# Rotation products on GpSimd without a stored negative, their last step on VectorE, and GpSimd's query norm held until the walk

## The chip, the cores and the metric

The kernel runs on one core of one Trainium2 chip. The metric is the time of one launch in microseconds (us); lower is better. TensorE is called PE in the profile, VectorE DVE, ScalarE ACT, GpSimd POOL; SP issues the DMAs.

## The reference, cut to what matters

The kernel computes three residual layers on x (4 x 128 tokens x 128 features): a masked cross attention over 2048 keys, a recurrent layer, and a small feed-forward layer. The change lies in the recurrent layer alone. Its core, for 16 heads with 16 features each, and per token a phasor (c, s), a decay and a key k, a query Q, two values v and a gate beta:

```python
det = (1.0 + ah) ** 2 + wh ** 2            # ah, wh: half of dt * alpha, dt * omega
c = (1.0 - ah ** 2 - wh ** 2) / det
s = 2.0 * wh / det
...
cbar, sbar = (mag2 * jnp.cos(theta), mag2 * jnp.sin(theta))     # theta = arctan2(s, c)
...
Q = Q / (jnp.linalg.norm(Q, axis=-1, keepdims=True) + 1e-06)
...
def step(S, inp):
    ct, st, kt, vt, bt = inp
    S0, S1 = (S[:, :, 0], S[:, :, 1])
    Sd = stack([ct * S0 + st * S1, -st * S0 + ct * S1])     # rotate and fade
    pred = jnp.einsum('bhsd,bhd->bhs', Sd, kt)
    Sn = Sd + bt * (vt - pred) * kt
    return (Sn, Sn)
```

The kernel does not rotate the state at each step. It takes the running product of all unit phasors up to each token (the total rotation), turns the values by it before the recurrence and turns what is read from the state back after it. What is left of the recurrence has only the decay in it.

## The kernel before, in words

All 128 partitions are lanes: 4 sequences x 16 heads x 2 parts of the state. A row of 128 numbers in a lane is one number per token. The 128 tokens are cut into 32 chunks of 4 (C = 4, NC = 32). Every engine has its own list of instructions, written out by hand in this order, and engines wait for each other by semaphores. The recurrent layer has these stages, which the steps of the prediction follow:

1. VectorE and ScalarE work out the gates and from them the unit phasor of every token (L1400 to L1455). VectorE writes it to a tile of k_split in three rows: minus the sine, the cosine, the sine. Each write raises `phasors_done`; GpSimd waits for 3 of them.
2. GpSimd forms the running product of phasors, a scan. `twist` (L698) is one complex multiplication of two rows of numbers: one instruction for the four real products (L701, 128 elements), one subtraction that gives both the real and the imaginary part (L704), which is possible because minus the sine is stored beside the sine, and `negate_im` (L709), which writes the new minus sine. Three such rounds run inside the chunks of four, a copy (L720) takes the totals of the 32 chunks, five rounds scan over these, and a last step (L731 twice, L735) multiplies each token by the total of all chunks before it. L735 raises `prefix_done`: its output is `turned`, the cosine and sine of the total rotation.
3. In the meantime VectorE works out decays, key couplings, and removes the coupling of keys inside a chunk, `eliminate(0, OWN)` (L1500, L1504), then fills the bank of decayed keys (L1523, three instructions). Then it waits for `prefix_done`, turns the values (L1526 to L1531), eliminates one more row, and starts the walk.
4. The walk (L1540, L1544, L1546, L1550) goes over the 32 chunks one after the other; each of its instructions waits for the one before it. After chunks 8, 15, 22 and 28 GpSimd is released to do the retrieval of that group (L475 to L489); VectorE does the last four chunks itself. Between the scan and its first group GpSimd works out the query norm (L738 to L761), with one piece by ScalarE in its middle (L1025, L1027), and ends with the factors `turn_cos` and `turn_sin`, which VectorE needs after the walk.
5. PE reads the lanes out, group norm, gate, output projection and the feed-forward layer follow.

Before the walk VectorE also waits for `key_lanes_copied` 4, raised by ScalarE's copies L1021.

## Time and profile before

| | |
|---|---|
| time, median of 3 runs | 226.85 us (226.57 to 227.19) |
| the profiled execution's own time | 227.15 us |
| its span in the trace | 225.4 us |
| busy: PE, DVE, ACT, POOL | 165.2, 154.3, 93.9, 89.0 us |
| attention ends, recurrent layer starts | about 108 us into the span |
| phasors handed to GpSimd | 139.3 us |
| rotation ready, values turned | 158.1 us |
| the walk | 162.3 to 200.5 us |

The span is the traced part of one execution; 1.75 us of that execution's time lie around it. All positions are microseconds from the start of the span. The totals of busy time say little here, because each stage is bound by another engine; PE for example is nearly idle from 146 to 190 us. So the stages are read one by one, from the chain that ended last and from the rows of the two engines that meet in each stage.

### The profile page before, as it was taken

The numbers are of one execution on the slowest core, as the hardware profiler recorded it, in microseconds if no ns is written. First come the engines' busy times: TensorE is split into PE (matmuls) and PEld (weight loads), VectorE is DVE, ScalarE is ACT, GpSimd is POOL, SyncE is SP. The second block draws the span as 40 slices with busy tenths as digits, with TensorE's granted clock in tenths as the row PEclk, the third lists the DMA queues.
The fourth block names the chain that finished last, engine by engine and source line by source line (L and its number), as shares of the span: only waits on it lengthen the run. The fifth ranks groups of instructions, "written<-read, shape, count | busy, mean of one in ns | idle before, by whom it ended". The sixth has DMA issues, their size and how long they took to land.

```text
span 225.4 us, 5452 instructions
## 1 busy us (share of the span) xinstructions
PE 165.2 (73%) x2125; PEld 103.0 (46%) x2125; DVE 154.3 (68%) x512; ACT 93.9 (42%) x147; POOL 89.0 (40%) x181
## 2 busy tenths in 40 slices
PE   7699799938979989978798988935051005997992
PEld 2343334422445445435546988811050003686871
DVE  4849764504656756101689789998888888898664
ACT  3465468723445554744435996602360000000221
POOL 5492999202021120200101002889725888881000
PEclk9999999995899999999999799985555555799999
DMA  5901101551032000057000000000000000000001
GB/s 150 358 27 54 36 3 31 74 71 18 5 70 31 3 1 4 0 134 243 5 3 4 4 3 3 3 0 0 0 1 0 0 0 0 0 4 1 3 0 47
DMA packets 8510, 7.86 MB, mean 35 GB/s; under 512 B 1392, under 2 KB 7584, under 8 KB 8480
## 3 DMA queue, kind: packets, MB, share of 16 engines
q1 hardware_dynamic: 8192, 7.38, 13.2%
q8 instruction: 19, 0.31, 0.6%
q10 hardware_dynamic: 288, 0.08, 0.1%
q14 instruction: 11, 0.09, 0.1%
HBM read 4.98 MB, written 0.26 MB: 23 GB/s over the span
## 4 chain that ended last, share of the span: by engine, by line
PE 37%; DVE 29%; issue 10%; ACT 9%; POOL 7%; DMA 4%; SPq 1%; DVEq 0%; ACTq 0%
PE SB L1790 6%; PE OT L1810 6%; DVE dot_terms L1540 5%; PE SA L1713 4%; DVE terms L1546 4%; PE SB L1787 4%; DVE k_stack L1550 4%; PE SA L1765 3%; DVE k_stack L1544 3%; DMA q_stack<-m_t 2%; POOL k_split L701 2%; DMA ctx_sb<-in_ctx_t 2%; PE SB L1654 2%; DVE k_stack L1350 2%; PE MI L1654 2%
## 5 line engine op out<-in xcount | busy, mean ns | idle before, releaser
L1128 DVE CUSTOM_DVE_ANT_0 junk<-SA,mask_neg 128x512 bf16<-128x512 f32 x58 | 37.8, 689 | 31.2 <-PE SA L1713 31.1
L875 ACT ACTIVATE probs<-SB 128x1024 f32<-128x1024 f32 x32 | 32.8, 1025 | 28.8 <-PE SB L1790 28.8
L1765 PE MATMUL SA<-id_sb 128*128 128x256 bf16 x198 | 26.1, 293 | 19.2 <-DVE k_stack L1550 18.8
L1765 PEld LDWEIGHTS SA<-id_sb 128*128 128x128 bf16 x198 | 20.6, 106 | 23.4 <-DVE k_stack L1550 19.1
L1810 PE MATMUL OT<-probs,v_ones 128*9 128x128 f32 x512 | 20.8, 282 | 0.6 <-ACT probs L875 0.6
L1790 PE MATMUL SB<-neg_id,mask_bf 128*128 128x512 bf16 x64 | 19.8, 391 | 0.0
L639 POOL TENSOR_SCALAR no_key<-head_maxima 128x8 f32<-128x8 f32 x6 | 1.5, 250 | 41.0 <-DVE head_maxima L1128 40.9
L1787 PE MATMUL SB<-q_stack,k_stack 51*128 51x128 bf16 x256 | 12.9, 221 | 6.1 <-DMA q_stack<-m_t 3.3
L1810 PEld LDWEIGHTS OT<-probs,v_ones 128*9 128x9 f32 x512 | 11.0, 91 | 8.6 <-issue 6.0
L1787 PEld LDWEIGHTS SB<-q_stack,k_stack 51*128 51x128 bf16 x256 | 7.4, 95 | 15.0 <-issue 8.3
L1039 ACT ACTIVATE probs<-SA 128x88 f32<-128x88 f32 x1 | 0.2, 245 | 33.1 <-PE SA L2109 33.1
L1713 PE MATMUL SA<-k_stack,q_stack 48*128 48x512 bf16 x58 | 13.0, 401 | 1.0 <-DVE head_maxima L1128 0.9
L2097 PE MATMUL SA<-w_out_sb,ctx_sb 128*128 128x128 f32 x16 | 3.8, 431 | 11.0 <-ACT w_eff L1036 11.0
L1540 DVE TENSOR_TENSOR dot_terms<-k_stack 128x68 f32<-128x68 f32 x32 | 10.2, 320 | 1.2
L701 POOL TENSOR_TENSOR k_split<-k_split 128x128 f32<-128x128 f32 x8 | 4.7, 585 | 15.9 <-DVE k_split L1453 15.3
L475 POOL TENSOR_TENSOR k_stack<-k_stack 128x112 f32<-128x112 f32 (+2 forms) x10 | 6.5, 679 | 8.2 <-DVE k_stack L1550 7.7
L1546 DVE TENSOR_TENSOR terms<-k_stack 128x80 f32<-128x80 f32 x32 | 8.7, 272 | 1.1
L2097 PEld LDWEIGHTS SA<-w_out_sb,ctx_sb 128*128 128x128 f32 x16 | 3.5, 330 | 11.3 <-ACT w_eff L1036 11.3
L2007 PE MATMUL SB<-ctx_sb,k_f 128*32 128x128 f32 x256 | 7.2, 273 | 1.7 <-DVE q_stack L1437 1.7
L1550 DVE TENSOR_REDUCE k_stack<-terms 128x16 f32<-128x80 f32 x32 | 7.6, 238 | 1.1
L1713 PEld LDWEIGHTS SA<-k_stack,q_stack 48*128 48x128 bf16 x58 | 3.2, 93 | 11.2 <-issue 4.4
L1544 DVE TENSOR_REDUCE k_stack<-dot_terms 128x4 f32<-128x68 f32 x32 | 7.2, 225 | 1.1
(378 smaller groups left out, 374.9 us busy)
## 6 DMA issues: line engine op xcount, KB each, us to landing
k_stack<-k_split SPq DMA_DIRECT2D x24, 64.0 KB
mask_sb<-in_mask SPq DMA_DIRECT2D x1, 768.0 KB, 6.3
ctx_sb<-in_ctx_t SPq DMA_DIRECT2D x1, 768.0 KB, 7.3
q_stack<-q_split SPq DMA_DIRECT2D x12, 48.0 KB
k_f<-in_w_qry SPq DMA_DIRECT2D x1, 512.0 KB, 3.8
x_sb<-in_x SPq DMA_DIRECT2D x1, 256.0 KB, 2.9
ctx_sb<-in_ctx_t SPq DMA_DIRECT2D x1, 256.0 KB, 4.7
mask_sb<-in_mask SPq DMA_DIRECT2D x1, 256.0 KB, 4.7
```

The source lines that it names most:

```text
L701: run(G.tensor_tensor(m, by_parts(src), by.rearrange("p a (o t) -> p a o t", o=1) .to_broadcast([P, 2, 2, n]), ALU.mult))
L875: nc.scalar.activation(probs[:, n % 3, :, :], SB[n % 2][:, :, :].rearrange("p a (c s) -> p (a c) s", c=4), ACT.Exp, scale=SCALE).then_inc( ...
L1128: nc.vector.tensor_tensor_reduce(junk[:, n % 2, :], score_bank(PAIRS * b + p, e), mask_neg[:, b, :], 1.0, -3.0e38, ALU.add, ALU.max, head_ ...
L1540: run(V.tensor_tensor(dot_terms[:, :, :], bank[:, :, SLOT * c].rearrange("p (o d) -> p o d", o=1) .to_broadcast([P, C, HD + 1]), kap_t[:, ...
L1544: run(V.tensor_reduce(coef[:, SLOT * c + 1:SLOT * (c + 1)], dot_terms[:, :, :], AX.X, ALU.add))
L1546: run(V.tensor_tensor(terms[:, :, :], bank[:, 0:HD, SLOT * c:SLOT * (c + 1)], coef[:, SLOT * c:SLOT * (c + 1)].rearrange("p (o j) -> p o j ...
L1550: last = V.tensor_reduce(bank[:, 0:HD, SLOT * (c + 1)], terms[:, :, :], AX.X, ALU.add)
L1713: MM(score_bank(pair_no, e), q_pair[rows_, p, S * b:S * (b + 1)], k_pair[b][rows_, p, :], start=True, stop=True).then_inc(score_done, 1)
L1765: MM(SA[1][:, 0:2 * P], id_half[:, 0:P], id_half[:, :], start=True, stop=True)
L1787: MM(SB[n % 2][:, e, S * i:S * (i + 1)], k_pair[b][rows_, p, P * t:P * (t + 1)], q_pair[rows_, p, S * b:S * (b + 1)], start=(i == 0), stop ...
L1790: last = MM(SB[n % 2][:, e, :], mask_bf[:, b, P * t:P * (t + 1)], neg_id4[:, :, :].rearrange("p a s -> p (a s)"), start=False, stop=True, ...
L1810: last = MM(OT[32 * j:32 * j + DH + 1, S * g:S * (g + 1)], v_ones[:, b, t, h, :], probs[:, (n - 1) % 3, 4 * e + i, :], start=(t == 0 and g ...
```

## The change

It has four parts.

- `twist` now keeps two rows (cosine, sine). It makes the four products with one instruction, and then the real part by a subtraction and the imaginary part by an addition, both 128x32 and with no wait between them. `negate_im` is gone; VectorE writes two phasor rows and the waits are for 2.
- The last step of the scan (two 256-element products, then one 256-element subtraction) leaves GpSimd. VectorE does it behind the bank's copies: two 256-element products and two 128-element sums.
- GpSimd waits for `prefix_done` 4 before its query norm. VectorE raises that after the second `eliminate`, right before the walk.
- On VectorE's way to the phasor, `half_alpha_dt` and its square stand before the wait for ScalarE's sigmoid instead of behind it.

```diff
@@ twist, the scan and the query norm on GpSimd
                 m = twisted[:, 0:4 * n].rearrange("p (a c t) -> p a c t", a=2, c=2)
-                run(G.tensor_tensor(m, by_parts(src), by.rearrange("p a (o t) -> p a o t", o=1)
-                                    .to_broadcast([P, 2, 2, n]), ALU.mult))
+                run(G.tensor_tensor(m, src.rearrange("p (o c) t -> p o c t", o=1).to_broadcast([P, 2, 2, n]),
+                                    by.rearrange("p a (o t) -> p a o t", o=1).to_broadcast([P, 2, 2, n]), ALU.mult))
                 settle()
-                run(G.tensor_tensor(dst[:, 1:3, :], m[:, 1, :, :], m[:, 0, :, :], ALU.subtract))
+                run(G.tensor_tensor(dst[:, 0, :], m[:, 0, 0, :], m[:, 1, 1, :], ALU.subtract))
+                run(G.tensor_tensor(dst[:, 1, :], m[:, 0, 1, :], m[:, 1, 0, :], ALU.add))
                 settle()
-            def negate_im(dst):
-                run(G.tensor_scalar(dst[:, 0, :], dst[:, 2, :], -1.0, 0.0, ALU.mult, ALU.add))
-                settle()
...
-            before = totals[r % 2][:, 0:2, pad - 1:pad - 1 + NC].rearrange("p a (c o) -> p a c o", o=1)
-            m = twisted.rearrange("p (a d c j) -> p a d c j", a=2, d=2, j=C)
-            for d in range(2):
-                run(G.tensor_tensor(m[:, :, d, :, :], phasor_c[:, d:d + 2, :, :], before.to_broadcast([P, 2, NC, C]),
-                                    ALU.mult))
-            settle()
-            m = twisted.rearrange("p (a d t) -> p a d t", a=2, d=2)
-            G.tensor_tensor(turned, m[:, 1, :, :], m[:, 0, :, :], ALU.subtract).then_inc(prefix_done, 1)
+            pool.nop().then_inc(prefix_done, 1)
...
             pool.wait_ge(rq_done, 1)
-
+            pool.wait_ge(prefix_done, 4)
             product("pool_tmp", "query_sumsq", "query_rroot")
@@ the phasor on VectorE
+            b_ = run(V.scalar_tensor_tensor(t("half_alpha_dt"), t("dt"), 0.5, softplus[:, 0, :], ALU.mult, ALU.mult))
+            need(b_)
+            tt(t("a_sq"), t("half_alpha_dt"), t("half_alpha_dt"), ALU.mult)
             dve.wait_ge(gates_sigmoid, 1)
-            run(V.scalar_tensor_tensor(t("half_alpha_dt"), t("dt"), 0.5, softplus[:, 0, :], ALU.mult, ALU.mult))
             a = run(V.scalar_tensor_tensor(t("half_omega_dt"), sig_om[:, :], col("freq"), t("dt"), ALU.mult, ALU.mult))
             need(a)
-            tt(t("a_sq"), t("half_alpha_dt"), t("half_alpha_dt"), ALU.mult)
...
-            V.tensor_tensor(phasor[:, 1, :], t("t4"), t("t8"), ALU.mult).then_inc(phasors_done, 1)
-            for slot, twice in ((2, 2.0), (0, -2.0)):
-                V.scalar_tensor_tensor(phasor[:, slot, :], t("half_omega_dt"), twice, t("t8"), ALU.mult, ALU.mult)\
-                    .then_inc(phasors_done, 1)
+            V.tensor_tensor(phasor[:, 0, :], t("t4"), t("t8"), ALU.mult).then_inc(phasors_done, 1)
+            V.scalar_tensor_tensor(phasor[:, 1, :], t("half_omega_dt"), 2.0, t("t8"), ALU.mult, ALU.mult)\
+                .then_inc(phasors_done, 1)
@@ the last step on VectorE, behind the bank's copies
             dve.wait_ge(prefix_done, 1)
+            for d in range(2):
+                a = run(V.tensor_tensor(mixed[:, :, d, :, :], phasor_c,
+                                        earlier[:, d:d + 1].to_broadcast([P, 2, NC, C]), ALU.mult))
+            need(a)
+            mixed = twisted.rearrange("p (a d t) -> p a d t", a=2, d=2)
+            V.tensor_tensor(cosp, mixed[:, 0, 0, :], mixed[:, 1, 1, :], ALU.subtract).then_inc(prefix_done, 1)
+            V.tensor_tensor(sinp, mixed[:, 1, 0, :], mixed[:, 0, 1, :], ALU.add).then_inc(prefix_done, 1)
+            dve.wait_ge(prefix_done, 3)
...
             eliminate(HD, HD + 1)
+            dve.nop().then_inc(prefix_done, 1)
             dve.wait_ge(key_lanes_copied, 4)
```

How it stands on the engines' lists. On GpSimd, the last round of the scan and what follows it, before (k_split holds the phasors, their totals and the scratch, q_stack and probs the rows of the query norm):

```order
L701 TENSOR_TENSOR k_split<-k_split 128x128 [waits pool_done]
L704 TENSOR_TENSOR k_split<-k_split 128x2x32 [waits pool_done]
L709 TENSOR_SCALAR k_split<-k_split 128x32 [waits pool_done]
L731 TENSOR_TENSOR k_split<-k_split 128x2x128 [waits pool_done]
L731 TENSOR_TENSOR k_split<-k_split 128x2x128
L735 TENSOR_TENSOR k_split<-k_split 128x256 [waits pool_done]
L738 TENSOR_TENSOR probs<-q_stack 128x128 [waits rq_done]
```

The same place on GpSimd in the changed kernel:

```order
L698 TENSOR_TENSOR k_split<-k_split 128x128 [waits pool_done]
L701 TENSOR_TENSOR k_split<-k_split 128x32 [waits pool_done]
L702 TENSOR_TENSOR k_split<-k_split 128x32
L721 TENSOR_TENSOR probs<-q_stack 128x128 [waits pool_done,prefix_done,rq_done]
L721 TENSOR_TENSOR probs<-probs,q_stack 128x128 [waits pool_done]
```

The three big instructions are gone, each round has one wait less, and the norm has a new one.

On VectorE, between the bank's copies and the second elimination, before (v_ones holds the values, k_stack the bank and the keys):

```order
L1523 TENSOR_TENSOR k_stack<-k_stack,q_stack 128x16x32
L1526 TENSOR_TENSOR probs<-v_ones,k_split 128x128 [waits prefix_done]
L1527 SCALAR_TENSOR_TENSOR probs<-v_ones,vec_sb,k_split 128x128
L1371 TENSOR_TENSOR probs<-probs 128x128 [waits dve_post]
L1531 TENSOR_TENSOR k_stack<-probs 128x128 [waits dve_post]
```

The same place on VectorE in the changed kernel:

```order
L1506 TENSOR_TENSOR k_stack<-k_stack,q_stack 128x16x32
L1513 TENSOR_TENSOR k_split<-k_split 128x2x128 [waits prefix_done]
L1513 TENSOR_TENSOR k_split<-k_split 128x2x128
L1517 TENSOR_TENSOR k_split<-k_split 128x128 [waits dve_post]
L1518 TENSOR_TENSOR k_split<-k_split 128x128
L1520 TENSOR_TENSOR probs<-v_ones,k_split 128x128 [waits prefix_done]
L1521 SCALAR_TENSOR_TENSOR probs<-v_ones,vec_sb,k_split 128x128
L1354 TENSOR_TENSOR probs<-probs 128x128 [waits dve_post]
L1525 TENSOR_TENSOR k_stack<-probs 128x128 [waits dve_post]
```

Four instructions have come in between the copies and the turned values; nothing else moves there.

## Rows read from the trace of the kernel before

**Rows 1.** The page's first line.
```profile
span 225.4 us, 5452 instructions
```

**Rows 2.** Chain that ended last, 100 to 226 us: start, length, what.
```profile
154.49 2.79 POOL k_split L731 x2
157.34 0.73 POOL k_split L735
```

**Rows 3.** Timeline of VectorE, 128 to 165 us: start, busy, engine, line, operation, shapes.
```profile
130.22 0.29 DVE L1405 SCALAR_TENSOR_TENSOR q_stack<-q_stack,v_ones 128x128 f32<-128x128 f32 x1 [0.84 <-ACT sig_om L981]
130.43 0.35 DVE L1406 SCALAR_TENSOR_TENSOR q_stack<-sig_om,vec_sb,q_stack 128x128 f32<-128x128 f32 x1
130.81 0.82 DVE L1371 TENSOR_TENSOR q_stack<-q_stack 128x128 f32<-128x128 f32 x3
...
138.22 0.29 DVE L1371 TENSOR_TENSOR probs<-q_stack,probs 128x128 f32<-128x128 f32 x1
138.54 0.29 DVE L1451 TENSOR_TENSOR k_split<-probs 128x128 f32<-128x128 f32 x1
138.76 0.48 DVE L1453 SCALAR_TENSOR_TENSOR k_split<-q_stack,probs 128x128 f32<-128x128 f32 x2
```

**Rows 4.** Timeline of ScalarE, 120 to 200 us; in brackets idle time before.
```profile
134.39 0.31 ACT L991 ACTIVATE q_stack<-q_stack 128x128 f32<-128x128 f32 x1 [0.37 <-DVE q_stack L1427]
...
154.61 0.60 ACT L1021 ACTIVATE k_stack<-SB 128x512 f32<-128x512 f32 x1 [1.11 <-PE SB L2086]
```

**Rows 5.** Groups of GpSimd, 139.3 to 154.45 us: shapes, count, busy us, mean ns, idle.
```profile
L701 POOL TENSOR_TENSOR k_split<-k_split 128x128 f32<-128x128 f32 x8 | 4.7, 585 | 15.9 <-DVE k_split L1453 15.3
L704 POOL TENSOR_TENSOR k_split<-k_split 128x64 f32<-128x64 f32 x8 | 3.9, 490 | 0.6
L709 POOL TENSOR_SCALAR k_split<-k_split 128x32 f32<-128x32 f32 x8 | 3.9, 482 | 0.7
```

**Rows 6.** Timeline of GpSimd, 128 to 172 us.
```profile
139.33 0.63 POOL L701 TENSOR_TENSOR k_split<-k_split 128x128 f32<-128x128 f32 x1 [15.29 <-DVE k_split L1453]
...
153.33 1.08 POOL L709 TENSOR_SCALAR k_split<-k_split 128x32 f32<-128x32 f32 x1
...
158.03 0.46 POOL L738 TENSOR_TENSOR probs<-q_stack 128x128 f32<-128x128 f32 x1
...
164.57 0.46 POOL L761 TENSOR_TENSOR probs<-probs,k_split 128x128 f32<-128x128 f32 x1
171.71 0.70 POOL L475 TENSOR_TENSOR k_stack<-k_stack 128x128 f32<-128x128 f32 x1 [6.68 <-DVE k_stack L1550]
```

**Rows 7.** Timeline of VectorE, 128 to 165 us, around the hand-over of the rotation.
```profile
128.63 0.43 DVE L1371 TENSOR_TENSOR v_ones<-v_ones 128x256 f32<-128x256 f32 x1 [0.59 <-ACT v_ones L978]
...
150.00 0.67 DVE L1504 TENSOR_TENSOR k_stack<-k_stack 128x256 f32<-128x256 f32 x1
...
153.31 2.08 DVE L1523 TENSOR_TENSOR k_stack<-k_stack 128x512 f32<-128x512 f32 x2
155.28 1.50 DVE L1523 TENSOR_TENSOR k_stack<-k_stack,q_stack 128x512 f32<-128x512 f32 x1
158.10 0.52 DVE L1526 TENSOR_TENSOR probs<-v_ones,k_split 128x128 f32<-128x128 f32 x1 [1.32 <-POOL k_split L735]
...
160.12 0.64 DVE L1500 TENSOR_TENSOR k_stack<-k_stack 128x32 f32<-128x32 f32 x3
```

**Rows 8.** Timeline of VectorE, 162 to 204 us: first instructions of walk steps.
```profile
162.30 0.34 DVE L1540 TENSOR_TENSOR dot_terms<-k_stack 128x68 f32<-128x68 f32 x1
...
164.60 0.56 DVE L1540 TENSOR_TENSOR dot_terms<-k_stack 128x68 f32<-128x68 f32 x1
...
166.01 0.28 DVE L1540 TENSOR_TENSOR dot_terms<-k_stack 128x68 f32<-128x68 f32 x1
...
171.60 0.28 DVE L1540 TENSOR_TENSOR dot_terms<-k_stack 128x68 f32<-128x68 f32 x1
...
180.35 0.28 DVE L1540 TENSOR_TENSOR dot_terms<-k_stack 128x68 f32<-128x68 f32 x1
```

More of the change, by code:

```diff
@@ L222, in perceiver_kernel @@
         turned = pair(ks_flat, 1)
-        three = lambda v: v.rearrange("p (a t) -> p a t", a=3)
-        phasor = three(ks_flat[:, 4 * S:7 * S])
+        pair_rows = lambda v: v.rearrange("p (a t) -> p a t", a=2)
+        phasor = pair_rows(ks_flat[:, 4 * S:6 * S])
         phasor_c = phasor.rearrange("p a (c j) -> p a c j", j=C)
         pad = NC // 2
-        totals = [three(ks_flat[:, lo:lo + 3 * (pad + NC)]) for lo in (0, 20 * S)]
+        totals = [pair_rows(ks_flat[:, lo:lo + 2 * (pad + NC)]) for lo in (0, 20 * S)]
         twisted = ks_flat[:, 16 * S:20 * S]
@@ L458, in perceiver_kernel @@
         key_sums = SB[0][:, 0, 0:S]
-        def by_parts(v):
-            return bass.AP(v.tensor, v.offset, [v.ap[0], [v.ap[1][0], 2], [v.ap[1][0], 2], *v.ap[2:]])
         DVE_CHUNKS = 4
@@ L700, in twist @@
                 m = twisted[:, 0:4 * n].rearrange("p (a c t) -> p a c t", a=2, c=2)
-                run(G.tensor_tensor(m, by_parts(src), by.rearrange("p a (o t) -> p a o t", o=1)
-                                    .to_broadcast([P, 2, 2, n]), ALU.mult))
+                run(G.tensor_tensor(m, src.rearrange("p (o c) t -> p o c t", o=1).to_broadcast([P, 2, 2, n]),
+                                    by.rearrange("p a (o t) -> p a o t", o=1).to_broadcast([P, 2, 2, n]), ALU.mult))
                 settle()
-                run(G.tensor_tensor(dst[:, 1:3, :], m[:, 1, :, :], m[:, 0, :, :], ALU.subtract))
-                settle()
-            def negate_im(dst):
-                run(G.tensor_scalar(dst[:, 0, :], dst[:, 2, :], -1.0, 0.0, ALU.mult, ALU.add))
+                run(G.tensor_tensor(dst[:, 0, :], m[:, 0, 0, :], m[:, 1, 1, :], ALU.subtract))
+                run(G.tensor_tensor(dst[:, 1, :], m[:, 0, 1, :], m[:, 1, 0, :], ALU.add))
                 settle()
             for w in totals:
-                run(G.memset(w[:, :, 0:pad], 0.0))
-                settle()
-                run(G.memset(w[:, 1, 0:pad], 1.0))
-            pool.wait_ge(phasors_done, 3)
+                run(G.memset(w[:, 1, 0:pad], 0.0))
+                run(G.memset(w[:, 0, 0:pad], 1.0))
+            pool.wait_ge(phasors_done, 2)
             for j in range(1, C):
-                twist(phasor_c[:, :, :, j], phasor_c[:, :, :, j], phasor_c[:, 0:2, :, j - 1], NC)
-                negate_im(phasor_c[:, :, :, j])
+                twist(phasor_c[:, :, :, j], phasor_c[:, :, :, j], phasor_c[:, :, :, j - 1], NC)
             run(G.tensor_copy(totals[0][:, :, pad:], phasor_c[:, :, :, C - 1]))
@@ L724, in _ @@
                 X, Y = totals[r % 2], totals[1 - r % 2]
[L725 to L726 removed]
+                twist(Y[:, :, pad:], X[:, :, pad:], X[:, :, pad - off:pad - off + NC], NC)
                 off, r = 2 * off, r + 1
[L728 to L735 removed]
+            pool.nop().then_inc(prefix_done, 1)
             def product(dst, x0, x1_):
@@ L1525, in _ @@
             dve.wait_ge(prefix_done, 1)
+            scanned = totals[(NC - 1).bit_length() % 2]
+            earlier = scanned[:, :, pad - 1:pad - 1 + NC].rearrange("p a (c o) -> p a c o", o=1)
+            mixed = twisted.rearrange("p (a d c j) -> p a d c j", a=2, d=2, j=C)
+            for d in range(2):
[6 more added lines that the diff above has]
+            dve.wait_ge(prefix_done, 3)
             run(V.tensor_tensor(t("v_cos"), v_own[:, :], cosp, ALU.mult))
@@ L2079, in _ @@
             last.then_inc(lanes_summed, 1)
-            pe.wait_ge(phasors_done, 3)
+            pe.wait_ge(phasors_done, 2)
             for i, z in enumerate((OT, MI)):
```

3 lines of the change are left out of this document (removed).

## The prediction

> **What bounds the kernel now.** I read the page first, then the chain that ended last, then the timelines of the engines that meet where the chain changes engine. The span is 225.4 us [rows 1]; the execution took 227.15, and the median of the runs is 226.85, so I work out a difference in the span and take it from 226.85. In the stretch that the change touches, the chain runs over VectorE to the phasors, then over GpSimd's scan and its last step [rows 2], back to VectorE, which turns the values, and then along the walk to its end. GpSimd starts 0.09 us after VectorE's last phasor row [rows 3, 6] and VectorE waits 1.32 us for GpSimd's last instruction [rows 7].
>
> But the chain hides how near the second path is. VectorE is busy almost without a pause from 139.2 us until its last bank copy ends at 155.28 + 1.50 = 156.78 [rows 7], while the scan without its last step was over at 153.33 + 1.08 = 154.41 [rows 6]. So the scan itself is already hidden; only its last step, 154.49 to 158.06 [rows 2], stands out. Faster rounds alone would be worth at most the 1.32 us of that wait.
>
> **Way to the phasors.** `half_alpha_dt` and its square leave the path behind the sigmoid: the first opens L1406 0.21 us earlier (130.43 - 130.22), the second is one of three in 0.82 us, some 0.2 us [rows 3]. That is 0.4 us on VectorE. The next link is ScalarE's logarithm L991, which had waited only 0.37 us behind its own earlier work [rows 4], so 0.37 us is what passes on. One of the two L1453 instructions goes: the pair takes 0.48, one such 0.29 (L1405), so 0.19 [rows 3]. Together 0.56 us, for VectorE's whole later list and for GpSimd, which starts at 139.33 - 0.56 = 138.77. At least 0.19 if the sigmoid part yields nothing.
>
> **The rounds on GpSimd.** Before, eight rounds and a copy take 139.33 to 154.41, 15.08 us [rows 6]. A 128x32 two-input instruction isn't in the trace on GpSimd. From 128 to 64 elements the mean falls from 585 to 490 ns [rows 5], so 32 elements would be about 440: 0.05 less than L704, 0.04 less than the L709 that it replaces, and one wait of 0.08 us between instructions (154.49 - 154.41) is gone. That is 0.17 x 8 = 1.4 us; the scan ends near 138.77 + 15.08 - 1.4 = 152.5. Bound on the other side: 16 small instructions at the 585 of a big one, (0.585 x 3 + 0.16) x 8 + 0.7 = 16.0 us, ends at 154.8. VectorE doesn't ask for the result before 155.8 (below), so at either end the rounds are worth nothing by themselves.
>
> **The last bank copy.** It took 1.50 us against a spacing of 0.99 us for the first two ((155.28 - 153.31) / 2) and 1.10 for one of them to its end [rows 7]; L731 was running on GpSimd beside it [rows 2]. With GpSimd idle from 152.5 I take 1.10, a gain of 0.40 us; none if the third copy's own layout costs it. It then ends at 156.78 - 0.56 - 0.40 = 155.8.
>
> **The last step on VectorE.** The 1.32 us wait [rows 7] goes, and four instructions come. A 256-element product takes 0.43 us with GpSimd quiet (128.63) [rows 7], a 128-element one 0.29, and independent neighbours overlap by about 0.08 (0.29 against the start-to-start 0.21 of 130.22 and 130.43) [rows 3]. So 0.35 + 0.43, then 0.21 + 0.29, and two waits for the own result of about 0.04 (138.22 to 138.54 is 0.32 for 0.29): 1.36 us. The nearest dear row is a 256-element instruction of single strided elements, 0.67 us [rows 7]; with two of these it is 1.9 us. The operands here lie side by side except for one repeated over four neighbours, so I stay at 1.36. The values are then turned at 155.8 + 1.36 = 157.2 instead of 158.10: the stretch gives 0.9 us.
>
> **The query norm held.** Before, the norm ran 158.03 to 165.03 [rows 6], beside the turning of the values. Four dependent instructions there took 158.10 to 160.12, 2.02 us [rows 7]; with a quiet GpSimd they are 0.21 + 3 x 0.33 = 1.20 (the spacings above). Gain 0.82 us, at worst nothing. The second elimination has small instructions and I count its gain against the added semaphore instruction before the walk: nothing together. The walk starts near 162.30 - 0.92 - 0.82 = 160.55.
>
> What it costs: the norm now lies wholly under the walk. Quiet steps take (171.60 - 166.01) / 5 = 1.12 us. With GpSimd busy, from 171.60 to 180.35, seven steps take 1.25: 0.13 more each. The first three steps, 162.30 to 166.01, took 3.71, 0.36 above quiet, since half of the norm was still running [rows 8]. All of it, 7 us less a pause for ScalarE of some 0.8, covers 5 to 6 steps: 0.7 us, or 0.35 more than before.
>
> Queued behind the held norm on GpSimd are ScalarE's reciprocal, its table load, sigmoids and the scaled terms, and GpSimd's retrieval groups. None is late: the norm ends near 160.55 + 7 + 0.3 = 167.9, and its first group is released with chunk 8, 9.4 us and some after the walk's start, near 170.3. It idled 6.68 us before that group [rows 6]; over 2 us are left. The last L1021 copy, for which the walk also waits, ends at 155.2 [rows 4], 5 us early.
>
> The Trainium skill (SBUF — State Buffer, Who interferes with whom) speaks against this part: a VectorE instruction with two SBUF inputs and a GpSimd instruction that reads SBUF exclude each other for the whole of the one that issued first. The 1.08 us of a 128x32 instruction at 153.33 beside a bank copy, against a mean of 482 ns [rows 5, 6], looks like it. Taken at its word it would give the first rival's time; the walk's own rows show much less.
>
> **Sum.** -0.56 (phasors) - 0.40 (copy) - 1.32 (wait) + 1.36 (last step) - 0.82 (values) + 0.35 (walk) = -1.4 us. 227.15 becomes 225.75 for the profiled execution, and the median 226.85 becomes 225.4.
>
> **Rival 1, the walk pays a full exclusion: no change.** Two instructions of each step have two SBUF inputs. If each that meets the norm (0.46 us each, nearly back to back) waits half of it out, 0.2 us times 11 is 2.2, or 1.85 more than before instead of 0.35: 226.9. For it speaks the blocked instruction above. Against it: beside the same density of GpSimd work, steps were 0.13 us longer, not 0.4 [rows 8].
>
> **Rival 2, slower.** The walk meets the norm at its worst row each time: L1540 at 164.60 took 0.56 where 0.28 is usual, and GpSimd's L761 was running to 165.03 [rows 6, 8]. Eleven such waits are 3.1 us, 2.7 more than before, against gains of 1.75 elsewhere: 227.8. It decides from 0.19 us per two-input instruction on (2.1 us over eleven, with the 0.36 paid before). The rows show 0.07.
>
> **Rival 3, the last step is dear and the neighbours don't speed up.** The last step at 1.9, the copy still 1.50, the values 0.4 instead of 0.8 better: -1.4 + 0.54 + 0.40 + 0.42 = 0, 226.8. Each has a row for it, but all three together are unlikely. Two of the three give -0.5.
>
> **How the numbers follow.** Forecast 0.74, its own range 224.7 (walk pays nothing extra, elimination gains 0.2, no cost for the semaphore) to 226.1. Rival 1 0.10, rival 3 0.08, rival 2 0.06, 0.02 left for the unforeseen. 0.3% is 0.7 us, about what a measurement tells from no change, so the border is 226.17. Faster: the forecast, and a part of rival 3: 0.77. Same: rivals 1 and 3 and the forecast's edge: 0.16. Slower: 0.07. The range 224.6 to 226.8 takes in the forecast, rival 3 and half of rival 1.
>
> **What would show it.** GpSimd's first product starts near 138.8 and its scan ends between 152 and 154.8, before VectorE's last copy ends; if VectorE then waits for GpSimd, the rounds were mis-sized. The third copy takes 1.1. The two 256-element products take about 0.43 and the walk starts 1.7 us earlier. GpSimd's norm starts at the walk, and the first six steps take 7.4 us against 6.7 quiet; GpSimd still idles over 1.5 us before its first group. From the walk's eighth chunk to the end all lengths are as before. The prediction is wrong if the first steps take over 8 us, or if the stretch from the phasors to the walk is not at least 1 us shorter.

## The result, and the profile after

The changed kernel took 224.12 us in the median of its four executions (223.43 to 227.58), the kernel before 226.71 in four (226.54 to 227.19). The ratio is 0.987, 95% interval 0.983 to 0.991. That is 2.6 us less, where 1.4 less had been forecast and the range ended at 224.6: the direction was right, the time was outside. Medians and ranges in this document hold all executions, while ratios and their intervals leave out those more than 1.5% above the fastest of their kernel, so that the two can point different ways. The executions of both kernels scatter far more than the first ones of before showed; this is the heart of what follows.

The first line of the page of the changed kernel answers to [rows 1]:

```profile
span 222.8 us, 5454 instructions
```

The span is 2.6 us shorter too. To see where, I cut each trace at three events: ScalarE's sigmoid of omega (the last thing before the changed stretch), the first instruction of the walk, and VectorE's sum behind it (L1561 before, L1556 after). ScalarE's timeline of the kernel before, then of the changed one:

```profile
129.84 0.28 ACT L981 ACTIVATE sig_om<-SA 128x128 f32<-128x128 f32 x1
```
```profile
128.52 0.28 ACT L964 ACTIVATE sig_om<-SA 128x128 f32<-128x128 f32 x1
```

The sum behind the walk, before and changed:

```profile
204.25 1.23 DVE L1561 TENSOR_REDUCE probs<-k_stack 128x40 f32<-128x640 f32 x1
```
```profile
201.71 1.23 DVE L1556 TENSOR_REDUCE probs<-k_stack 128x40 f32<-128x640 f32 x1
```

This is the surprise: 1.32 us are won before the first changed instruction matters. VectorE's timeline of the changed kernel from the phasors to the walk answers to [rows 3, 7, 8]:

```profile
137.07 0.28 DVE L1436 SCALAR_TENSOR_TENSOR k_split<-q_stack,probs 128x128 f32<-128x128 f32 x1
...
149.50 0.57 DVE L1057 TENSOR_TENSOR q_stack<-q_stack,probs 128x128 f32<-128x128 f32 x1 [0.31 <-DVE k_stack L1487]
...
151.62 2.09 DVE L1506 TENSOR_TENSOR k_stack<-k_stack 128x512 f32<-128x512 f32 x2
153.60 1.11 DVE L1506 TENSOR_TENSOR k_stack<-k_stack,q_stack 128x512 f32<-128x512 f32 x1
154.58 0.77 DVE L1513 TENSOR_TENSOR k_split<-k_split 128x256 f32<-128x256 f32 x2
155.38 0.29 DVE L1517 TENSOR_TENSOR k_split<-k_split 128x128 f32<-128x128 f32 x1
...
155.91 0.29 DVE L1520 TENSOR_TENSOR probs<-v_ones,k_split 128x128 f32<-128x128 f32 x1
...
157.15 0.44 DVE L1483 TENSOR_TENSOR k_stack<-k_stack 128x32 f32<-128x32 f32 x3
...
159.21 0.57 DVE L1535 TENSOR_TENSOR dot_terms<-k_stack 128x68 f32<-128x68 f32 x1 [0.21 <-DVE k_stack L1487]
```

L1057 is the first instruction behind the elimination inside the chunks. In the kernel before it is L1074, on VectorE's timeline:

```profile
150.99 0.29 DVE L1074 TENSOR_TENSOR q_stack<-q_stack,probs 128x128 f32<-128x128 f32 x1 [0.31 <-DVE k_stack L1504]
```

The third copy takes 1.11 us instead of 1.50, no wait is left ahead of the rotation (it was 1.32), the two 256-element products take 0.77 together, and the values are turned in 1.24 us (155.91 to 157.15) instead of 2.02. GpSimd's timeline of the changed kernel:

```profile
137.44 0.63 POOL L698 TENSOR_TENSOR k_split<-k_split 128x128 f32<-128x128 f32 x1 [16.03 <-DVE k_split L1436]
...
144.88 1.04 POOL L702 TENSOR_TENSOR k_split<-k_split 128x32 f32<-128x32 f32 x1
...
150.21 0.30 POOL L702 TENSOR_TENSOR k_split<-k_split 128x32 f32<-128x32 f32 x1
159.20 0.45 POOL L721 TENSOR_TENSOR probs<-q_stack 128x128 f32<-128x128 f32 x1 [8.69 <-DVEq L1528]
...
165.85 0.45 POOL L744 TENSOR_TENSOR probs<-probs,k_split 128x128 f32<-128x128 f32 x1
169.06 1.99 POOL L472 TENSOR_TENSOR k_stack<-k_stack 128x128 f32<-128x128 f32 x3 [2.76 <-DVE k_stack L1545]
```

The scan is over at 150.5, 4.1 us before VectorE wants it; the norm starts with the walk, and 2.76 us are left of GpSimd's 6.68 us of idling before its first group.

The stretches of all thirteen traces, as differences of the starts of the named instructions (the column "behind it" ends with the span), and beside them the median time of all executions, with their number, and that of the kernel before from the same chip at the same time:

```
kernel              sigmoid at   to the walk   walk   behind it   time         before
before                129.84        32.46      41.95    21.15     226.71 (4)
changed               128.52        30.69      42.50    21.09     224.12 (4)   226.71 (4)
b_nops                128.36        32.43      41.93    21.08     228.14 (4)   227.66 (17)
a_again               129.64        30.68      42.53    21.15     227.03 (6)   227.66 (17)
a_free_norm           129.62        32.96      41.73    21.09     228.96 (4)   227.66 (17)
a_last_on_pool        129.90        30.39      42.52    21.09     226.20 (10)  227.66 (17)
a_old_order           127.35        31.01      42.52    21.12     225.02 (2)   226.21 (3)
a_old_rounds          130.09        30.72      42.53    21.16     226.04 (2)   226.21 (3)
b_hold                127.57        31.57      42.51    21.15     223.65 (2)   226.21 (3)
b_new_rounds          127.28        31.99      41.75    21.08     224.13 (2)   226.21 (3)
a_last_on_pool_2      126.73        30.42      42.49    22.66     224.68 (6)   227.84 (23)
a_third               125.94        30.67      42.49    22.70     225.64 (12)  227.84 (23)
a_last_late           129.72        30.49      42.54    22.65     226.59 (8)   227.84 (23)
```

The changed kernel is there three times, and its two middle columns agree within 0.04 us; the first moves by 3.7. So in this kernel a difference of 0.1 us can be read from a stretch of two traces, and a difference of 1 us can hardly be read from a handful of times. By its stretches the change is worth -1.77 + 0.55 = -1.2 us in the two middle stretches.

### The profile page after: what moved, and what is told of

Same layout as the page of the kernel before. It is cut to its first block, busy times and chain, and to the rows that moved or that the text cites. A ratio compares the mean times of both kernels' runs of the same rounds, so it can differ in the third digit from the quotient of the medians.

```text
span 222.8 us, 5454 instructions
## 1 busy us (share of the span) xinstructions
PE 163.8 (74%) x2125; PEld 102.5 (46%) x2125; DVE 154.6 (69%) x515; ACT 93.7 (42%) x147; POOL 84.4 (38%) x178
## 4 chain that ended last, share of the span: by engine, by line
PE 37%; DVE 35%; ACT 11%; issue 9%; DMA 4%; SPq 1%; DVEq 0%; ACTq 0%
PE SB L1785 6%; PE OT L1805 5%; DVE dot_terms L1535 5%; DVE terms L1541 4%; PE SB L1782 4%; PE SA L1708 4%; DVE k_stack L1545 4%; PE SA L1760 3%; DVE k_stack L1539 3%; DMA q_stack<-m_t 2%; DVE k_stack L1483 2%; PE SB L1649 2%; DMA ctx_sb<-in_ctx_t 2%; DVE k_stack L1333 2%; PE MI L1649 2%
## 5 line engine op out<-in xcount | busy, mean ns | idle before, releaser
L858 ACT ACTIVATE probs<-SB 128x1024 f32<-128x1024 f32 x32 | 32.8, 1024 | 27.0 <-PE SB L1785 27.0
L1760 PE MATMUL SA<-id_sb 128*128 128x256 bf16 x198 | 25.1, 286 | 15.3 <-DVE k_stack L1545 15.0
L1760 PEld LDWEIGHTS SA<-id_sb 128*128 128x128 bf16 x198 | 20.1, 104 | 19.0 <-DVE k_stack L1545 15.2
L1782 PE MATMUL SB<-q_stack,k_stack 51*128 51x128 bf16 x256 | 13.1, 224 | 3.9 <-DMA q_stack<-m_t 3.3
L1535 DVE TENSOR_TENSOR dot_terms<-k_stack 128x68 f32<-128x68 f32 x32 | 10.7, 334 | 1.3 <-DVE k_stack L1487 0.2
```

What stands on the lines that cost most here:

```text
L858: nc.scalar.activation(probs[:, n % 3, :, :], SB[n % 2][:, :, :].rearrange("p a (c s) -> p (a c) s", c=4), ACT.Exp, scale=SCALE).then_inc( ...
L1535: run(V.tensor_tensor(dot_terms[:, :, :], bank[:, :, SLOT * c].rearrange("p (o d) -> p o d", o=1) .to_broadcast([P, C, HD + 1]), kap_t[:, ...
L1760: MM(SA[1][:, 0:2 * P], id_half[:, 0:P], id_half[:, :], start=True, stop=True)
L1782: MM(SB[n % 2][:, e, S * i:S * (i + 1)], k_pair[b][rows_, p, P * t:P * (t + 1)], q_pair[rows_, p, S * b:S * (b + 1)], start=(i == 0), stop ...
```

## The experiments

### Is the first stretch the change's, or luck?

**a_again**: the changed kernel, unedited.

> The changed kernel once more, in five rounds. Its first trace shows three stretches: up to the start of ScalarE's sigmoid of omega 128.52 us (129.84 before), from there to the walk 30.69 (32.46 before), from the walk's start to VectorE's sum behind it 42.50 (41.95 before). Theory A (the change is worth the 1.2 us of its own stretches, the other 1.3 us of the first stretch are the luck of that execution in the attention stage): the last two stretches repeat within 0.1 us, the first one scatters, and over rounds the difference is 1.2 to 3 us. Theory B (the first stretch is systematically shorter in this program): the first stretch is again near 128.5 and the difference over the rounds again near 2.6 to 3.

Measured: stretches 30.68 and 42.53; the sigmoid at 129.64, 1.1 us later than in the first trace of the same kernel. On this chip 17 executions of the kernel before lay between 223.35 and 230.08 us, and six of this one between 225.72 and 230.10. The medians say 0.6 us less (227.03 against 227.66), the ratio of the comparable executions says more, 1.012 (1.003 to 1.021). Theory A holds in its traces: the middle stretches repeat, the first one doesn't. The times by themselves would have misled in both measurements.

**b_nops**: the kernel before, with empty instructions behind the attention stage.

```diff
-            dve.nop()
+            for _ in range(8):
+                dve.nop()
...
-            pool.nop()
+            for _ in range(4):
+                pool.nop()
             G = nc.gpsimd
```

> The kernel before with 7 more empty instructions on VectorE and 3 on GpSimd behind the attention stage, where both engines wait for the last residual anyway: no work changes, only the program's length. Theory A: stretches 32.46 and 41.95 as before within 0.1, the first stretch up to 129.8 plus or minus 1.5 by luck, time 226.7. Theory B in its form that a few instructions more shift the program: the first stretch shortens by 1 to 1.5 us, time near 225.4.

Measured: 32.43 and 41.93, as before; the sigmoid at 128.36, 1.5 us earlier than before. So the old work also shows the early first stretch. By itself this fits theory B too, as it is another program; with a_again, where one program shows both, luck of the execution is what remains. (In time it took 228.14 us in the median of four, against 227.66.) Where the first stretch parts can be seen in TensorE's timeline around 49 us, its first scores of the second sequence. Before and `a_again`, the late ones:

```profile
49.98 0.40 PE L1787 MATMUL SB<-q_stack,k_stack 51*128 51x128 bf16 x8 [2.76 <-issue]
```
```profile
49.34 0.40 PE L1782 MATMUL SB<-q_stack,k_stack 51*128 51x128 bf16 x8 [2.31 <-issue]
```

The changed kernel's first trace and `b_nops`, the early ones:

```profile
49.09 0.40 PE L1782 MATMUL SB<-q_stack,k_stack 51*128 51x128 bf16 x8 [0.57 <-issue]
```
```profile
48.78 0.40 PE L1789 MATMUL SB<-q_stack,k_stack 51*128 51x128 bf16 x8 [0.51 <-issue]
```

And the same stretches of the kernel before and of b_nops by engine (busy us and instructions of PE, PEld, DVE, ACT, POOL; then the granted clock, DMA share, GB/s):

```profile
25.00:47.00 22.00, 19.10 (x282) 8.56 (x282) 13.52 (x42) 15.07 (x20) 14.80 (x26) 1.00 0.26 43
47.00:63.00 16.00, 11.35 (x124) 4.68 (x125) 7.31 (x23) 5.61 (x8) 1.52 (x8) 0.79 0.19 24
```
```profile
25.00:47.00 22.00, 19.17 (x266) 7.68 (x264) 13.07 (x42) 15.00 (x20) 14.35 (x26) 0.92 0.22 42
47.00:63.00 16.00, 13.31 (x162) 6.60 (x164) 7.79 (x24) 6.69 (x10) 2.87 (x14) 0.89 0.16 35
```

In the late form TensorE waits some 2.5 us at 47 us and then works at a granted clock of 0.79 on average, partly at the lower of its two levels. In the early form part of the time from 25 to 47 us is already at the lower level (0.92) and TensorE arrives later, the wait is nearly gone and the clock behind it is better. Six of the thirteen traces have a wait of 2.3 to 2.8 us there, and in all six the sigmoid is at 129.62 to 130.09. In the other seven the wait is 0.6 us or less and the sigmoid at 125.94 to 128.52.

The granted clock sorts all thirteen traces. In all six late ones it is 1.00 from 25 to 47 us and 0.79 from 47 to 63. In all seven early ones it is 0.92 from 25 to 47; behind that it is 0.89 in three, with the sigmoid at 127.35 to 128.52, and 1.00 in four, with the sigmoid at 125.94 to 127.57. So it is a matter of when in an execution the clock falls to its lower level, and a fall early in the stage goes with an earlier end of it. Whether the clock is the cause or follows from another difference no run separates, and what decides when it falls stays open; the changed instructions come only after it, and both forms appear with the one program.

**a_third**: the changed kernel again, twelve executions beside 23 of before.

> The changed kernel a third time. If the 2.6 us of its first measurement are 1.2 of the change and 1.4 of luck in the attention stage: time 1.2 us below before, within about 1 us; stretches 30.69 and 42.5. If they are the program's: 2.6 again.

Measured: 225.64 us median against 227.84, 2.2 us less; ratio of the comparable executions 0.9925 (0.988 to 0.997), 1.7 us less, give or take 1. The stretches are 30.67 and 42.49. That interval reaches from 0.7 to 2.7 us: the 1.2 of the traces lie inside it, and the 2.6 of the first measurement at its very edge, so the times alone would not have told the two theories apart; the traces do. In the three traces from this chip the part behind the walk is 1.6 us longer, and here too the clock differs. The six microseconds ahead of VectorE's sum, in the changed kernel's first trace and in `a_third`:

```profile
195.71:201.71 6.00, 5.67 (x53) 5.14 (x52) 5.38 (x19) 0.24 (x1) 3.63 (x7) 1.00 0.01 3
```
```profile
193.10:199.10 6.00, 5.67 (x28) 4.95 (x27) 5.38 (x19) 0.24 (x1) 3.63 (x7) 0.50 0.01 3
```

The granted clock is 0.50 to 0.52 there in these three traces, wholly or nearly at the lower level, and 1.00 in the other ten; the stretch behind is 22.65 to 22.70 us in the three and 21.08 to 21.16 in the ten. The walk itself does not lengthen (42.49 to 42.54): it runs on VectorE and GpSimd.

### Part by part

**a_free_norm**: without the hold.

```diff
             pool.wait_ge(rq_done, 1)
-            pool.wait_ge(prefix_done, 4)
...
+            pool.wait_ge(prefix_done, 3)
             G.tensor_tensor(T["turn_cos"][:, :], T["query_gate"][:, :], turned[:, 0, :], ALU.mult)
```

> The changed kernel with the query norm not held: it starts as soon as the scan is over and waits for the rotation only ahead of its last two products. The prediction's account: the norm now runs from about 150.6 to 157.6, beside VectorE's bank copies and last step; the copies and the last step lose 1 to 1.5 us to it (third copy 1.5 instead of 1.1, the turned values 2.0 instead of 1.2 at worst), the walk wins back 0.6 us (41.9 instead of 42.5). Net 0.3 to 0.9 us slower than the changed kernel. Rival: the hold only moves the cost, net within 0.2 us.

Measured: 32.96 to the walk (2.27 more), walk 41.73 (0.77 less): 1.5 us slower than the changed kernel, more than expected, and 0.3 slower than before. VectorE's timeline and GpSimd's, of this kernel:

```profile
153.22 2.31 DVE L1506 TENSOR_TENSOR k_stack<-k_stack 128x512 f32<-128x512 f32 x2
...
157.97 0.56 DVE L1520 TENSOR_TENSOR probs<-v_ones,k_split 128x128 f32<-128x128 f32 x1
...
160.02 0.94 DVE L1483 TENSOR_TENSOR k_stack<-k_stack 128x32 f32<-128x32 f32 x3
```
```profile
153.25 1.32 POOL L721 TENSOR_TENSOR q_stack<-q_stack,probs 128x128 f32<-128x128 f32 x1
```

Moved earlier, the norm collides with everything from 151.6 to 160.8 us. The one at 153.25 takes 1.32 instead of 0.56, and with the pause for ScalarE in its middle its second half still meets the turning of the values. The 2.27 us are 0.50 ahead of the copies, 0.35 in them, 0.10 in the last step, 0.81 in the turning and 0.50 in the second elimination. So in the changed kernel the hold protects all of that, while in the kernel before it could only protect the turning.

**b_hold**: the kernel before with the hold alone.

```diff
             pool.wait_ge(rq_done, 1)
+            pool.wait_ge(prefix_done, 2)
...
             eliminate(HD, HD + 1)
+            dve.nop().then_inc(prefix_done, 1)
```

> The kernel before with the hold alone: the query norm waits until VectorE has done the second elimination. The prediction's account with the sizes now measured: turning of the values 0.8 us shorter, elimination 0.1 shorter, 0.1 for the semaphore, walk 0.55 us longer: sigmoid to walk 31.6 to 31.7, walk 42.5, net 0.3 us faster. Rival (the hold is the main gain, since without it the changed kernel was 1.5 us slower): net 1 us faster or more.

Measured: 31.57 and 42.51, net -0.33. The account held to 0.1 us. The values are turned in 1.23 us, as quickly as in the changed kernel, while the wait for the rotation stays:

```profile
155.85 0.29 DVE L1527 TENSOR_TENSOR probs<-v_ones,k_split 128x128 f32<-128x128 f32 x1 [1.31 <-POOL k_split L735]
...
157.08 0.44 DVE L1501 TENSOR_TENSOR k_stack<-k_stack 128x32 f32<-128x32 f32 x3
```

(Its two executions took 222.75 and 224.56, and a reader of times would have called it the best kernel; its sigmoid was at 127.57.)

**a_last_on_pool** and **a_last_on_pool_2**: the changed kernel with the last step back on GpSimd.

```diff
-            pool.nop().then_inc(prefix_done, 1)
+            for d in range(2):
+                run(G.tensor_tensor(mixed[:, :, d, :, :], phasor_c,
+                                    earlier[:, d:d + 1].to_broadcast([P, 2, NC, C]), ALU.mult))
+            settle()
+            G.tensor_tensor(turned[:, 0, :], mixed[:, 0, 0, :], mixed[:, 1, 1, :], ALU.subtract).then_inc(prefix_done, 1)
+            G.tensor_tensor(turned[:, 1, :], mixed[:, 1, 0, :], mixed[:, 0, 1, :], ALU.add).then_inc(prefix_done, 1)
```

> The changed kernel with the last step of the scan back on GpSimd (two products of 256, two sums of 128), norm still held. The scan ends near 150.6 in the changed kernel's trace, VectorE's third copy at 154.7. GpSimd's last step needs about 3 us beside the copies and would end near 153.8 to 154.5, so VectorE would not wait for it, and its own 1.3 us of last step are saved; against that the third copy is slowed by up to 0.5. Theory A1 (moving the last step to VectorE was a loss once the rounds are short): walk starts 0.7 to 1.2 us earlier than in the changed kernel. Theory A2 (moving it was the gain): walk starts 0.5 us or more later, since the two exclude each other.

> The changed kernel with the last step left on GpSimd, once more and in five rounds: by its stretches it is 1.5 us shorter than before (72.91 against 74.41 from the sigmoid to VectorE's sum behind the walk), the changed kernel 1.2 (73.20). The stretches repeat within 0.05. Over the rounds, since the attention stage scatters by 3 us in every kernel, the difference in time is -1.5 with an uncertainty of about 1 us. If the first stretch were systematic in a program, it would be at 113.2 at ScalarE's xn_t copy again, as in the first look.

Measured: 30.39 and 30.42 to the walk, 0.3 us less than the changed kernel; the walk is the same. GpSimd's and VectorE's timelines of the first of the two:

```profile
151.98 1.29 POOL L721 TENSOR_TENSOR k_split<-k_split 128x256 f32<-128x256 f32 x2
153.35 0.45 POOL L725 TENSOR_TENSOR k_split<-k_split 128x128 f32<-128x128 f32 x1
153.76 0.51 POOL L726 TENSOR_TENSOR k_split<-k_split 128x128 f32<-128x128 f32 x1
```
```profile
152.80 0.62 DVE L1362 TENSOR_TENSOR probs<-v_ones,q_stack 128x128 f32<-128x128 f32 x1
153.46 0.49 DVE L1362 TENSOR_TENSOR probs<-probs 128x128 f32<-128x128 f32 x1
153.87 2.29 DVE L1514 TENSOR_TENSOR k_stack<-k_stack 128x512 f32<-128x512 f32 x2
156.03 1.09 DVE L1514 TENSOR_TENSOR k_stack<-k_stack,q_stack 128x512 f32<-128x512 f32 x1
157.00 0.29 DVE L1517 TENSOR_TENSOR probs<-v_ones,k_split 128x128 f32<-128x128 f32 x1
```

With the shorter rounds GpSimd is done at 154.3, 2.7 us before VectorE asks. VectorE saves 1.3 us (its last step of 1.20, and the turning now begins 0.12 before the end of the third copy) and pays 1.0 us for what GpSimd does beside it: 0.86 in the small instructions ahead of the copies (0.62 instead of 0.29) and 0.16 in the copies. So neither of my two theories had the size: the move was a small loss, 0.3 us, not 0.7 to 1.2. In time the ten executions of `a_last_on_pool` show no clear difference, 226.20 us median against 227.66, ratio 0.996 (0.986 to 1.006); the six of `a_last_on_pool_2` do, 224.68 us against 227.84, ratio 0.988 (0.982 to 0.995). By the stretches it is 1.5 us below before and 0.3 below the changed kernel, and the best that was run.

**a_last_late**: the same, but GpSimd's last step released only at the copies.

```diff
-            tt(t("t4"), t("beta_recip"), t("vp_scale"), ALU.mult)
+            V.tensor_tensor(t("t4"), t("beta_recip"), t("vp_scale"), ALU.mult).then_inc(prefix_done, 1)
...
             settle()
+            pool.wait_ge(prefix_done, 1)
```

> The last step on GpSimd as in the run before, but released only when VectorE comes to its bank copies, so that these four GpSimd instructions meet only the copies. If two-input instructions of the two engines exclude each other for their whole length (the rule weighed in the prediction), copies of 1.0 and GpSimd's 0.65, 0.65, 0.45, 0.5 follow one another: from VectorE's L1065 (2.1 us ahead of the copies) to the turned values 7.3 to 7.6 us, against 6.10 with the last step early and 6.41 in the changed kernel; sigmoid to walk 31.6 to 31.9. If they share: 5.2 and 29.5.

Measured: 6.64 us from L1066 to the start of the turning (150.27 to 156.91) and 30.49 to the walk. Both lie between the two forecasts, the first nearer to exclusion (7.3) than to sharing (5.2), the second in the middle. GpSimd, then VectorE:

```profile
152.61 2.62 POOL L722 TENSOR_TENSOR k_split<-k_split 128x256 f32<-128x256 f32 x2 [0.36 <-DVE probs L1511]
155.30 1.16 POOL L726 TENSOR_TENSOR k_split<-k_split 128x128 f32<-128x128 f32 x1
```
```profile
150.27 0.42 DVE L1066 TENSOR_TENSOR q_stack<-q_stack,probs 128x128 f32<-128x128 f32 x1 [0.31 <-DVE k_stack L1496]
...
152.38 2.47 DVE L1515 TENSOR_TENSOR k_stack<-k_stack 128x512 f32<-128x512 f32 x2
154.69 1.48 DVE L1515 TENSOR_TENSOR k_stack<-k_stack,q_stack 128x512 f32<-128x512 f32 x1
156.91 0.29 DVE L1518 TENSOR_TENSOR probs<-v_ones,k_split 128x128 f32<-128x128 f32 x1 [0.74 <-POOL k_split L727]
```

GpSimd's products take 1.31 each (0.65 when early), its first sum 1.16. Copies and last step together, 152.38 to 156.88 (L727 starts at 156.43 and takes 0.45), are 4.5 us; one after the other they would be 3.1 + 2.2 = 5.3, wholly beside each other 3.1. That it still came within 0.1 us of `a_last_on_pool` is due to something else: the stretch from the phasors to L1066 took 11.62 us here and 12.04 to 12.12 in the other kernels with the new rounds, while its scan took half a microsecond longer. The code there is the same. My reading is that how the two engines' instructions fall between each other moves some 0.4 us from one to the other; no run tests it.

**a_old_rounds**: the changed kernel with the old rounds and three phasor rows; last step on VectorE (its two sums as one 256-element subtraction, since minus the sine is there again) and hold as changed. The rounds, cut:

```diff
-                run(G.tensor_tensor(dst[:, 0, :], m[:, 0, 0, :], m[:, 1, 1, :], ALU.subtract))
-                run(G.tensor_tensor(dst[:, 1, :], m[:, 0, 1, :], m[:, 1, 0, :], ALU.add))
+                run(G.tensor_tensor(dst[:, 1:3, :], m[:, 1, :, :], m[:, 0, :, :], ALU.subtract))
                 settle()
+            def negate_im(dst):
+                run(G.tensor_scalar(dst[:, 0, :], dst[:, 2, :], -1.0, 0.0, ALU.mult, ALU.add))
+                settle()
```

> The changed kernel with the old rounds on GpSimd: minus the sine stored, one 64-element subtraction and a 32-element scaling in place of two 32-element sums, three phasor rows. Last step on VectorE and hold stay. Theory C (the new rounds are worth nothing themselves and cost VectorE 0.4 us by meeting its instructions between the phasors and 149.5 us, 12.23 us in the changed kernel against 11.83 before for the same work): sigmoid to walk 30.69 - 0.4 + 0.2 for the third phasor row = 30.5. Theory D (the prediction: rounds hidden, no cost either way): 30.9. Theory E (short rounds are a gain): 31.2 or more.

Measured: 30.72, between C and D. The scan ended 2.3 us later on GpSimd and VectorE did not mind. The third phasor row cost 0.2 (handed over 9.12 us after the sigmoid, 8.92 in the changed kernel), VectorE won 0.27 back before its instruction that answers to L1057 and lost 0.19 behind it, up to the copies, beside the longer scan:

```profile
151.00 0.29 DVE L1068 TENSOR_TENSOR q_stack<-q_stack,probs 128x128 f32<-128x128 f32 x1 [0.31 <-DVE k_stack L1499]
...
153.31 2.08 DVE L1518 TENSOR_TENSOR k_stack<-k_stack 128x512 f32<-128x512 f32 x2
```

With the last step on VectorE, the new rounds and their two phasor rows together are worth nothing (0.03 us).

**b_new_rounds**: the kernel before with the new rounds and two phasor rows; last step on GpSimd, norm free, old order.

> The kernel before with the new rounds alone (two phasor rows, two 32-element sums; last step still on GpSimd, norm not held, old order). The scan with its last step ends on GpSimd before VectorE's copies do, so the 1.32 us wait goes, 0.19 comes from the phasor row; but the norm follows at once and meets the copies and the turning of the values, and the rounds cost VectorE up to 0.4. If GpSimd's neighbourhood is what decides: sigmoid to walk 32.0 to 32.8, no gain over 32.46. If only the wait counts, as the chain of before has it: 31.0.

Measured: 31.99 and 41.75: 0.47 and 0.20 less, 0.67 together. The 31.99 is what was forecast if work beside GpSimd decides (32.0 to 32.8), not the 31.0 that counts the wait alone. VectorE, from its instruction that answers to L1057:

```profile
148.67 0.57 DVE L1064 TENSOR_TENSOR q_stack<-q_stack,probs 128x128 f32<-128x128 f32 x1 [0.31 <-DVE k_stack L1493]
...
151.66 2.48 DVE L1512 TENSOR_TENSOR k_stack<-k_stack 128x512 f32<-128x512 f32 x2
153.97 1.30 DVE L1512 TENSOR_TENSOR k_stack<-k_stack,q_stack 128x512 f32<-128x512 f32 x1
```

The wait for the rotation is gone, 1.43 us with the overlap of the next instruction, but nearly all of it comes back beside GpSimd: 0.46 between the phasors and L1064, 0.67 from there to the copies (2.99 us instead of 2.32) and 0.14 in the copies. What is left of the gain is mostly the phasor row (0.21) and the norm that runs earlier (0.15 in the turning, 0.20 in the walk). So here the rounds do pay, 0.67. They and the move of the last step are two cures for the one 1.32 us wait; the second adds nothing to the first.

**a_old_order**: `half_alpha_dt` and its square behind the sigmoid again.

> The changed kernel with half_alpha_dt and its square back behind the wait for the sigmoid. Stretches in the traces so far: from ScalarE's sigmoid of omega to the walk 30.68 and 30.69 in the changed kernel, 32.46 before; from the walk's start to VectorE's sum behind it 42.50 and 42.53, before 41.95. The prediction's account: 0.37 us more in the first, so 31.06. Rival (the freed time is lost to GpSimd again on VectorE's way to the copies): under 0.15 more.

Measured: 31.01, 0.32 more than the changed kernel (0.36 of it at the hand-over), about as the prediction had it (0.37).

## Why the prediction missed, step by step

**The step that failed is the one that seemed to need no working**: the difference in the span is taken from 226.85, as if the rest of the kernel stood still, with 0.3% as "about what a measurement tells from no change". The change in its own stretches came out as worked out, within 0.1 us. The three runs shown of before lay within 0.6 us of each other, and I took that for the scatter of the kernel. Later 17 executions of the same kernel lay between 223.35 and 230.08, and 23 between 224.61 and 231.40. The first stretch, which ends at the sigmoid, was 1.32 us shorter in the trace of the changed kernel; with the -1.28 of the changed stretches that is the 2.6 of the span. That the medians differ by 2.6 as well is luck of the same kind, as far as the record goes: only one execution of the four was traced, and the medians of `a_again` and `a_third` differed from those beside them by 0.6 and 2.2. The sigmoid lies anywhere from 125.94 to 130.09 in the thirteen traces; by that a range would have been, as an estimate, some 2 us wider at both ends, and no sum over the changed instructions can narrow it.

**The sum itself**, trace against trace, after minus before, with the forecast beside it:

```
                                        forecast   measured
sigmoid to phasors handed over            -0.56      -0.57
phasors to L1057 (L1074)                   0         +0.40
L1057 to the copies                        0         -0.20
the copies                                -0.40      -0.38
wait for the rotation                     -1.32      -1.32
last step on VectorE                      +1.36      +1.20
turning of the values                     -0.82      -0.78
second elimination, semaphore              0         -0.12
the walk                                  +0.35      +0.55
behind the walk                            0         -0.06
sum                                       -1.39      -1.28
```

- The way to the phasors: right, also that ScalarE's 0.37 us of idling caps the first part; a_old_order shows 0.36 for it at the hand-over.
- The rounds: right that in this kernel they are hidden and the scan ends early (150.5 with the phasors at 137.4, that is 13.1 us, where 13.7 were worked out; before it was 15.08). The small sums took 0.25 to 0.31 undisturbed, so the 440 ns estimated from disturbed means was too high. Missed was that they meet VectorE: +0.40 in the stretch with the densest instructions, which the sum put at nothing. `a_old_rounds` gives 0.27 of that back, `a_last_late` shows that it can also fall the other way. By luck for the sum, 0.20 came back between L1057 and the copies and 0.12 in the second elimination, which it had put at nothing too. The opening claim, that faster rounds alone would be worth at most the 1.32 us of the wait, held: `b_new_rounds` got 0.67, since most of the wait came back beside GpSimd.
- The third copy, the wait, the last step, the values: each within 0.16 us. The dear row of 0.67 for strided elements did not apply.
- The walk: the first six steps took 159.21 to 166.71, 7.50 us (7.4 forecast), so rivals 1 and 2 are out. The whole walk grew by 0.55 instead of 0.35, 0.43 of it in these six steps, which had taken 7.07 before. The page of the Trainium skill (SBUF — State Buffer, Who interferes with whom) speaks of an exclusion by the one that issued first. The walk shows when it bites; VectorE's rows of the changed kernel:

```profile
160.62 0.28 DVE L1535 TENSOR_TENSOR dot_terms<-k_stack 128x68 f32<-128x68 f32 x1
...
163.43 0.43 DVE L1541 TENSOR_TENSOR terms<-k_stack 128x80 f32<-128x80 f32 x1
...
165.86 0.54 DVE L1541 TENSOR_TENSOR terms<-k_stack 128x80 f32<-128x80 f32 x1
```

  The instruction at 165.86 begins 0.01 us after GpSimd's L744 and takes 0.54 instead of 0.24. The one at 163.43 begins inside GpSimd's L721 (163.31, 0.45) and is 0.19 late; the first of the walk, at 159.21, took 0.57, beside GpSimd's from 159.20. Only three of the first twelve two-input instructions of the walk were held up like this; where VectorE's came first, GpSimd's was stretched instead (0.70 for a scaling that takes 0.30 at 160.28):

```profile
161.84 0.70 POOL L732 TENSOR_SCALAR probs<-probs 128x128 f32<-128x128 f32 x1
```

  The direction of the rule agrees with these rows. Its size does not: the instruction at 165.86 lost 0.30 us to one that had 0.44 left, VectorE's at 162.31 began while this scaling ran and took its usual 0.24, and in `a_last_late` long instructions of both engines took 4.5 us where strict exclusion gives 5.3. The measurement decides: the price that rival 1 made of the rule (0.2 us each) was three times too high, 0.07 on average.
- Rival 3 is out: all three of its rows came out on the cheap side.

What the experiments add to the account is which part earns it. Order 0.32; third phasor row 0.2; hold 0.33 in the kernel before, but 1.5 in the changed one, because with a shorter scan the free norm would run into the copies; new rounds with their two phasor rows 0.67 alone and nothing beside the moved last step; the last step on VectorE a loss of 0.3 on top of these. So these worths do not add up to one sum: each depends on which others are there. The chain of before, which showed the last step on GpSimd as the bound, pointed to a move that the shorter rounds had already made needless.

Open stays what decides when the clock falls in an execution, and with it the form of the attention stage, and why `a_last_late` had the cheaper meeting between phasors and L1066.

## What to carry to other kernels

Cut two traces at events on either side of the change and compare the pieces; here the pieces of 30 and 42 us that VectorE and GpSimd bind repeated within 0.05 us while whole executions moved by 7. Before trusting three times that agree, look whether a stage that the change doesn't touch is the same in both traces, and where the granted clock falls in each.

When VectorE and GpSimd work side by side with two-input instructions, the finish of GpSimd's chain is only part of its cost: what it runs beside is the other. Holding work of GpSimd's that nobody waits for until VectorE is in a stretch of small, dependent instructions was worth 1.5 us in the changed kernel, where the work would else have met long copies, and 0.33 in the kernel before, where it would not.

## What the runs showed of the hardware

- In the changed kernel a 128x32 sum on GpSimd takes 0.25 us undisturbed (150.00) and 1.04 beside VectorE's 128x768 product of an elimination (144.88). The same 128x128 product of the norm takes 0.56 under the walk (160.66) and 1.32 beside a 128x512 copy (`a_free_norm`, 153.25).
- Back to back and unlinked, two small GpSimd instructions start 0.21 us apart (150.00 and 150.21 in the changed kernel); with a wait for its own result the next starts 0.08 after the end (150.00 behind 149.46 + 0.46).
- The kernel's time can move by 7 us from execution to execution (223.35 to 230.08 on one chip) with nothing changed; the first of these had a mean granted TensorE clock of 0.905, the last 0.863. In the traces the clock falls to its lower level at different places of the one program. A fall at 47 us goes with a wait in the attention stage and a sigmoid 1.1 to 4.2 us later than one between 25 and 35 us, where the clock is 0.83 in those seven traces; a stretch at 0.50 to 0.52 just before VectorE's sum goes with 1.6 us more behind it.
